# A graph-attention and expert kernel: its first phase rearranged, edge list slices loaded later, loop branches announced

## The edit

Setup: x's first supertile is loaded first, and three more behind the attention vectors; W1 has a semaphore of its own and is worked into its attention columns between the counting steps; what belongs to W2, the router, the biases and the batch norm is loaded by SyncE and worked on in the last supertiles of the phase. Batch-norm vectors come as rows and are transposed. In the loop ScalarE issues the load of x four supertiles ahead, and loads the expert weights one matrix at a time into one staging tile per name. SyncE loads the windows of three groups; the rest it loads in the aggregation, three groups ahead, and VectorE computes `place` there group by group. `Fori` gets `hint_back_edge=True`, in the expert phase too; `spare` ends a loop some turns earlier and writes those turns out.

```diff
-def ring(eng, count, front, back, slots=2):
+def ring(eng, count, front, back, slots=2, spare=0):
...
-    turns = (count - 1) // slots
+    turns = (count - 1) // slots - spare
     if turns > 1:
-        with eng.Fori(1, turns) as k:
+        with eng.bass.Fori(1, turns, engines=[eng.engine], hint_back_edge=True) as k:
...
+def fill_window(sp, v, t, b):
+    first = sp.value_load(v["starts_i"][0:1, bass.ds(t, 1)], min_val=0, max_val=v["E"])
+    sp.dma_start(v["windows"][:, bass.ds(t, 1), :],
+                 v["edge_list"][bass.ds(first, TILE), :].unsqueeze(1)).then_inc(v["window_loaded"][b], 16)
...
-        stage = {n: sb(ctx, f"stage_{n}", [P, NE, KD, FH]) for n in wh}
+        stage = {n: sb(ctx, f"stage_{n}", [P, KD, FH]) for n in wh}
...
         @block.sync
-            def load(i, b, k):
-                wait_count(sp, z_ready, i - 3)
...
-            def fill_windows(i, b, k):
...
-                for j in range(NT // NSUPER):
...
-            ring(sp, NSUPER, load, fill_windows, 4)
+            for i in range(1, 4):
+                load_x(sp, i, i)
...
+            for t in range(WINDOWS_AHEAD * GROUP):
+                fill_window(sp, v, t, t // GROUP)
             for b in range(4):
                 sp.wait_ge(h_stored[b], 16 * (NSUPER // 4))
+            sp.wait_ge(params_loaded, PARAMS)
...
         @block.gpsimd
-            pool.wait_ge(bn_loaded, 320)
...
             ring(pool, NSUPER, power, back, 4)
+            pool.wait_ge(bn_ready, 1)
+            n = 1
+            for l in range(2):
...
         @block.scalar
-            for name in wh:
-                for e in range(NE):
-                    act.dma_start(stage[name][:, e], v[name][e].rearrange("(k p) n -> p k n", p=P)).then_inc(stage_loaded[name], 16)
+            def load_stage(e, q):
+                if not isinstance(e, int) or 0 <= e < NE:
+                    act.wait_ge(stage_used[q], e + 1)
+                    act.dma_start(stage[names[q]][:], v[names[q]][bass.ds(e, 1)].rearrange("e (k p) n -> p (e k) n", p=P)).then_inc(stage_loaded[q], 16)
...
             def evac_zT(i, b, k):
                 act.wait_ge(zTp_ready, i + 1)
+                if not (isinstance(i, int) and i + 4 > last):
+                    load_x(act, i + 4, b)
                 wait_count(act, h_ready, (i - 1) * SUPER)
                 nc.scalar.activation(zT[b % 2][:], zTp[b % 2][:], ACT.Copy).then_inc(zT_ready, 1)
...
+                if b != 1:
+                    load_stage(k - 1 if b == 0 else k, (b - 2) % 4)
                 if in_loop(k) and b < len(names):
                     high_part(k - 1, b)
-            ring(act, NSUPER, evac_zT, evac_h, 4)
+            ring(act, NSUPER, evac_zT, evac_h, 4, 1)
...
         @block.vector
-            dve.wait_ge(params_loaded, PARAMS)
...
             def normalise(i, b, k):
...
+                if isinstance(i, int) and i == last - 1:
+                    second_layer()
...
 # aggregation, SyncE
-            ring(sp, NG, load, stores_later(store, NG, SLOTS), SLOTS)
+            def windows_and_store(g, b, k):
+                if not (isinstance(g, int) and g + WINDOWS_AHEAD >= NG):
+                    sp.wait_ge(v["window_loaded"][b], 16 * GROUP * (k + 1))
+                    for j in range(GROUP):
+                        fill_window(sp, v, (g + WINDOWS_AHEAD) * GROUP + j, b)
+                store_before(g, b, k)
+            ring(sp, NG, load, windows_and_store, SLOTS, 1)
...
 # aggregation, GpSimd
                 wait_count(pool, sums_ready, (g - 2) * GROUP)
+                pool.wait_ge(v["window_loaded"][b], 16 * GROUP * (k + 1))
...
 # aggregation, VectorE
-            nc.vector.scalar_tensor_tensor(out=place[:], in0=windows[:, :, 1], scalar=bad_far[:, 0:1], in1=v["tile_base"][:],
-                                           op0=ALU.add, op1=ALU.subtract).then_inc(place_ready, 1)
...
                 if u == 5:
                     wait_count(dve, sums_ready, (g - 2) * GROUP)
+                    here = bass.ds(g * GROUP, GROUP)
+                    dve.wait_ge(v["window_loaded"][b], 16 * GROUP * (k + 1))
+                    nc.vector.scalar_tensor_tensor(out=place[:, here], in0=windows[:, here, 1], scalar=bad_far[:, 0:1],
+                                                   in1=v["tile_base"][:, here], op0=ALU.add, op1=ALU.subtract).then_inc(place_ready, 1)
+                    dve.wait_ge(place_ready, g + 2)
...
```

More of the change, by code:

```diff
@@ L153, in gnn_ffn @@
         bo3 = sb(top, "bo3", [2 * QUAD + NE, D], F32R)
+        window_loaded = [sem(f"window_loaded{b}") for b in range(WINDOWS_AHEAD)]
         with ExitStack() as tables:
@@ L211, in phase_edges_and_layer1 @@
         W2T = sb(ctx, "W2T", [P, KHID, D // P, P])
-        stage = {n: sb(ctx, f"stage_{n}", [P, NE, KD, FH]) for n in wh}
+        stage = {n: sb(ctx, f"stage_{n}", [P, KD, FH]) for n in wh}
         Wr_sb = sb(ctx, "Wr_sb", [P, KD, NE])
         bo_all = sb(ctx, "bo_all", [2 * QUAD + NE, D])
-        bn = {n: sb(ctx, f"bn_{n}", [P, NE, KH]) for n in
-              ("fb1", "g1", "be1", "m1", "v1", "fb2", "g2", "be2", "m2", "v2")}
+        bn_names = (("fb1", "g1", "be1", "m1", "v1"), ("fb2", "g2", "be2", "m2", "v2"))
+        bn_rows = sb(ctx, "bn_rows", [5 * NE * KH, 2, P])
+        bn_cols = sb(ctx, "bn_cols", [P, 2, 5 * NE * KH])
+        bn = {n: bn_cols[:, l, q * NE * KH:(q + 1) * NE * KH].rearrange("p (e c) -> p e c", c=KH)
+              for l in range(2) for q, n in enumerate(bn_names[l])}
         bnt = sb(ctx, "bnt", [P, NE, KH])
@@ L221, in phase_edges_and_layer1 @@
         set_p = ps(ctx, "set_p", [P, 512])
[L223 to L226, removed]
+        ends_loaded, W1_loaded, params_loaded, bn_loaded, bn_ready = (
+            S(n) for n in ("ends_loaded", "W1_loaded", "params_loaded", "bn_loaded", "bn_ready"))
+        stage_loaded = [S(f"stage_loaded{q}") for q in range(len(wh))]
+        stage_used = [S(f"stage_used{q}") for q in range(len(wh))]
+        const_ready, pairs_ready, list_stored = (S(n) for n in ("const_ready", "pairs_ready", "list_stored"))
         before_ready, before_used, counted, falls_ready, starts_ready = (
             S(n) for n in ("before_ready", "before_used", "counted", "falls_ready", "starts_ready"))
-        window_loaded = S("window_loaded")
+        window_loaded = v["window_loaded"]
         pe_set, att_ready, dve_set = S("pe_set"), S("att_ready"), S("dve_set")
@@ L232, in phase_edges_and_layer1 @@
         h_stored = [S(f"h_stored{b}") for b in range(4)]
-        stats_seen, var_ready, rstd_ready, z_ready, zTp_ready, zT_ready, h_ready, hrow_ready = (
-            S(n) for n in ("stats_seen", "var_ready", "rstd_ready", "z_ready", "zTp_ready", "zT_ready", "h_ready", "hrow_ready"))
+        var_ready, rstd_ready, z_ready, zTp_ready, zT_ready, h_ready, hrow_ready = (
+            S(n) for n in ("var_ready", "rstd_ready", "z_ready", "zTp_ready", "zT_ready", "h_ready", "hrow_ready"))
         stage_split, dve_chain, pool_chain = S("stage_split"), S("dve_chain"), S("pool_chain")
         last = NSUPER - 1
+        EARLY = ECOLS // 4
         names = list(wh)
-        split_in_loop = min(NE, (NSUPER - 1) // 4 - 1)
+        split_in_loop = NE
         assert split_in_loop == (NSUPER - 1) // 4 - 1
@@ L243, in phase_edges_and_layer1, with load_x @@
         expert = lambda t, e: t[:, bass.ds(e, 1)].rearrange("p o k n -> p (o k n)")
-        PARAMS = 16 * (KD + KHID + 2 * HEADS + 2 * (D // P) + 7)
+        PARAMS = 16 * (KHID + 2 * (D // P) + 7)
+        def load_x(eng, i, b):
+            if isinstance(i, int) and i == last:
+                eng.dma_start(xin[b][0:TAIL // SUPER], row_view(x, i, TAIL)).then_inc(x_loaded[b], 16)
+            else:
+                eng.dma_start(xin[b][:], row_view(x, i)).then_inc(x_loaded[b], 16)
         block = ctx.enter_context(nc.Block())
@@ L249, in _ @@
         def _(sp):
+            few = ctx.enter_context(nc.allow_non_contiguous_dma(reason='vectors of parameters, once'))
+            load_x(sp, 0, 0)
             sp.wait_ge(const_ready, 1)
@@ L278, in _ @@
-            ring(sp, NSUPER, load, fill_windows, 4)
-            sp.wait_ge(window_loaded, 16 * NT)
+            sp.wait_ge(att_ready, 1)
+            for h in range(HEADS):
+                c, r = h * CH // P, h * CH % P
+                sp.dma_start(att[r:r + CH, c, HEADS + h:HEADS + h + 1],
+                             v["ad1"][h:h + 1, :].rearrange("o c -> c o")).then_inc(W1_loaded, 16)
+            for i in range(1, 4):
+                load_x(sp, i, i)
+            sp.dma_start(edge_list[E:E + TILE, :].rearrange("(o e) t -> o e t", o=1), pad[:]).then_inc(list_stored, 16)
@@ new lines, in _ @@
+            sp.wait_ge(pairs_ready, 1)
+            sp.dma_start(edge_list[0:E, :].rearrange("(p c) t -> p c t", c=ECOLS), pairs[:]).then_inc(list_stored, 16)
+            for k in range(KHID):
+                sp.dma_start(W2x[:, k, 0:D], v["W2"][k * P:(k + 1) * P, :]).then_inc(params_loaded, 16)
```

(140 more changed lines are left out.)

65 lines of the change are left out of this document (12 added, 53 removed).

## The computation

```python
def _L0_gnn_ref(x, edge_index, W1, att_src1, att_dst1, b1, W2, att_src2, att_dst2, b2):
    ...
    def gat_conv(x, src, dst, W, a_s, a_d, b, heads, ch):
        h = (x @ W).reshape(-1, heads, ch)
        al_s = jnp.einsum('nhc,hc->nh', h, a_s)
        al_d = jnp.einsum('nhc,hc->nh', h, a_d)
        e = jax.nn.leaky_relu(al_s[src] + al_d[dst], NEG_SLOPE)
        ...            # softmax of e over the edges of one dst: alpha
        out = jax.ops.segment_sum(alpha[:, :, None] * h[src], dst, num_segments=N)
        return out.reshape(-1, heads * ch) + b
    ...
    h1 = jax.nn.relu(gat_conv(x, src, dst, W1, att_src1, att_dst1, b1, H, C1))   # 4 heads of 64
    return gat_conv(h1, src, dst, W2, att_src2, att_dst2, b2, 1, OUT)            # 1 head of 256
...
x = x + _L0_gnn_ref(_layernorm(x, axis=-1), edge_index, ...)
# 8 experts of 256x256: relu(bn1(z W1 + b1)), relu(bn2(. W2 + b2)), . Wo + bo, weighted by softmax(z Wr + br)
x = x + _L0_ffn_ref(_layernorm(x, axis=-1)[None], ...)[0]
```

## The kernel as it stood

| | before |
| --- | --- |
| time, median of 3 runs | 3677.22 us (3677.08 to 3678.36) |
| profiled execution, its own time | 3678.43 us |
| span of its profile | 3676.7 us |
| busy: TensorE / VectorE / ScalarE / GpSimd | 3447.7 / 2595.2 / 2189.0 / 744.7 us |
| second phase begins (first instruction behind the first) | 283.65 us |
| TensorE busy in 50 to 100, 200 to 300, 900 to 1000 us | 47.0 of 50, 69.0 of 100, 99.4 of 100 us |
| bytes moved by DMA | 220.05 MB, mean 60 GB/s |

### Its profile

How to read it: one execution, slowest core, us unless ns; L and a number is a source line. 1 busy time by engine, 2 the same in 40 slices (tenths; PEclk the granted TensorE clock), 3 DMA queues, 4 the chain that set the end, 5 groups by cost and what they waited for, 6 DMA issues and landing times.

```text
span 3676.7 us, 61897 instructions
## 1 busy us (share of the span) xinstructions
PE 3447.7 (94%) x19866; PEld 2959.8 (80%) x19866; DVE 2595.2 (71%) x6755; ACT 2189.0 (60%) x3685; POOL 744.7 (20%) x793
## 2 busy tenths in 40 slices
PE   7886888829999999999999999999999999999999
PEld 5665677618888888888888888888888888888888
DVE  6556777737767777777777677767777777777675
ACT  2442444416666666666666666666666666666666
POOL 3434433122111211111121112111211211121110
PEclk9998999959999999999999999999999999999999
DMA  7555555321111100110010011001100110011110
GB/s 198 173 163 148 147 149 149 107 69 41 30 30 42 45 29 29 50 36 29 29 58 29 29 36 51 29 29 40 46 29 29 52 34 29 29 56 30 29 24 13
DMA packets 192165, 220.05 MB, mean 60 GB/s; under 512 B 58140, under 2 KB 166514, under 8 KB 191994
## 3 DMA queue, kind: packets, MB, share of 16 engines
q1 hardware_dynamic: 133194, 125.73, 12.0%
q0 software_dynamic: 28800, 85.56, 7.7%
q10 hardware_dynamic: 30000, 7.07, 0.9%
HBM read 154.97 MB, written 63.32 MB: 59 GB/s over the span
## 4 chain that ended last, share of the span: by engine, by line
PE 67%; ACT 6%; issue 3%; DVE 3%; POOL 0%; DMA 0%; ACTq 0%; DVEq 0%; POOLq 0%
PE e_u L1459 40%; PE e_y L1491 22%; ACT e_h_hi L1215 3%; DVE e_gat L1271 2%; ACT e_msg_hi L1192 1%; ACT e_h L1215 1%; PE e_misc L1408 1%; PE e_misc L1428 1%; PE e_misc L1421 1%; PE e_misc L1448 1%; PE e_misc L1440 0%; PE e_misc L1434 0%; POOL e_gat L1164 0%; DVE e_msg_hi L1267 0%; PE e_misc L1398 0%
## 5 line engine op out<-in xcount | busy, mean ns | idle before, releaser
L1215 ACT ACTIVATE e_h<-e_u,bn_shift,bn_scale 128x512 f32<-128x512 f32 (+1 forms) x1280 | 988.2, 772 | 968.3 <-PE e_u L1459 968.3
L1353 DVE TENSOR_TENSOR e_h_lo<-e_h,e_h_hi 128x512 fp32r<-128x512 f32 (+1 forms) x1280 | 916.7, 729 | 702.9 <-ACT e_h_hi L1215 696.1
L1215 ACT ACTIVATE e_h_hi<-e_u,bn_shift,bn_scale 128x512 fp32r<-128x512 f32 (+1 forms) x1280 | 977.3, 763 | 0.0
L1491 PE MATMUL e_y<-Wo_hi,e_h_hi 128*128 128x256 f32 x2512 | 716.1, 285 | 1.0 <-DVE e_acc L1370 1.0
L1491 PE MATMUL e_y<-Wo_hi,e_h_lo 128*128 128x256 f32 x2512 | 710.0, 283 | 0.0
L1491 PE MATMUL e_y<-Wo_lo,e_h_hi 128*128 128x256 f32 x2512 | 709.9, 283 | 0.0
L1370 DVE SCALAR_TENSOR_TENSOR e_acc<-e_y,e_share,e_acc 128x256 f32<-128x256 f32 x1256 | 526.9, 476 | 51.2 <-PE e_y L1491 50.4
L1155 POOL TENSOR_TENSOR e_rstd<-e_vare,eps_half 128x4 f32<-128x4 f32 x40 | 57.2, 1430 | 2223.4 <-DVE e_vare L1307 2223.4
L1459 PE MATMUL e_u<-e_z_hi,fW_hi 128*128 128x512 f32 (+1 forms) x1280 | 506.1, 395 | 0.1
L1459 PE MATMUL e_u<-e_h_hi,fW_hi 128*128 128x512 f32 (+1 forms) x1280 | 499.1, 390 | 0.0
L1459 PE MATMUL e_u<-e_z_hi,fW_lo 128*128 128x512 f32 (+1 forms) x1280 | 498.6, 390 | 0.0
(11 more groups left out here) (204 smaller groups left out, 4349.9 us busy)
## 6 DMA issues: line engine op xcount, KB each, us to landing
h_table<-hrow POOLq DMA_DIRECT2D x40, 528.0 KB, 3.7
g_own<-h_table SPq DMA_DIRECT2D x20, 1056.0 KB, 10.3
h_table<-g_res SPq DMA_DIRECT2D x20, 1032.0 KB, 7.4
e_own<-h_table SPq DMA_DIRECT2D x40, 516.0 KB, 3.9
xin<-in_x SPq DMA_DIRECT2D x39, 512.0 KB, 3.8
e_xin<-in_x SPq DMA_DIRECT2D x39, 512.0 KB, 4.8
out<-e_acc SPq DMA_DIRECT2D x39, 512.0 KB, 3.2
stage_fW<-in_L_ffn_W ACTq DMA_DIRECT2D x16, 256.0 KB, 6.9
```

The costliest lines, as they stand in the source:

```text
L1215: ins = nc.scalar.activation(o[:, c, 0:w], up[l][:, c, 0:w], ACT.Relu, bias=shift[l][:, e, c:c + 1], scale=scale[l][:, e, c:c + 1])
L1353: nc.vector.tensor_tensor(h_lo[l][e % 2][:, c, 0:w], h[l][:, c, 0:w], h_hi[l][e % 2][:, c, 0:w].bitcast(F32), ALU.subtract).then_inc(lo_re ...
L1491: ins = nc.tensor.matmul(yp[:, j, :], hh[:, c, j * P:(j + 1) * P], ww[:, e, c, :], start=(n == 0), stop=(n == len(terms) - 1))
```

## Timing with the edit

Run time stayed within half a per cent, down by 0.16%.

With the change the kernel takes 3672.4 us (median of 12 runs, 3669.47 to 3676.47) against 3678.09 us (12 runs, 3668.83 to 3681.26) of the kernel before: ratio 0.9984, 95% interval 0.9977 to 0.9992. That is 5.7 us less, where 52 were forecast.

| stretch, from the two traces (us) | before | after | difference | forecast |
| --- | --- | --- | --- | --- |
| start to the first moments | 33.89 | 30.52 | -3.4 | -8 |
| first to last moments (39 steps) | 225.1 | 201.0 | -24.1 | -45 |
| last moments to the first instruction of the aggregation | 24.7 | 38.7 | +14.1 | +4 |
| aggregation, to the first load of the expert phase | 461.7 | 467.2 | +5.5 | -3 |
| expert phase | 2931.3 | 2931.4 | +0.1 | 0 |

A forecast was written before the change was run, and what follows sets the result against it. The prediction took TensorE's 4.43 us step as the first phase's floor, allowing 4.85 per supertile: 3677 - 45 (loop) - 8 (start) + 4 (end) + 5 (place) - 8 (loop returns) = 3625 us, 3600 to 3646 in 8 of 10 cases.

The forecast's parts named there:

- the wait for x would go: First phase: moving x's loads to ScalarE, four buffers in flight, should remove most of VectorE's 68.1 us wait for x.
- I take 4.85: First phase's loop: 4.85 us per supertile forecast, from some 6.0, above TensorE's floor of 4.43; minus 45 us.
- The loop's term: First phase's loop over forty supertiles: forecast to become 45 us shorter, at 4.85 us per supertile.
- Some 6.0 each: First phase before the change: forty supertiles from 40.52 to about 277 us, taken as some 6.0 us per supertile.
- VectorE and GpSimd disturb each other: First phase's loop: one reason given for forecasting 4.85 us per supertile instead of the 4.43 floor; no separate size.
- The start, minus 8 forecast: Before the first moments, at 33.89 us: counting ends near 26, batch-norm chain no longer holds GpSimd; minus 8 us.
- The end, plus 4: First phase's end: the batch-norm chain, with two powers of 2.94 us, now stands behind the last store; plus 4 us.
- plus 5 for the place computation: Aggregation: a place computation per group, 20 times some 0.3 us, costs about 5 us.
- minus 8 for the announced loops: Aggregation: the stall at a loop's return, 2.92 us on VectorE, comes about four times and should shrink; minus 8 us.
- The way to the other side that was named: Slower case, chance 0.03: saturated DMA keeps the step near 6 us, slices disturb 20 groups' gathers; time near 3705 us.
- the expert phase would not move: Expert phase, TensorE over 99% busy: untouched but for its loop branches, given nothing, 0 us.

## Review

### Why the prediction was wrong

The prediction was 3625 us, 3600 to 3646, faster with 0.94; measured were 3672.4 against 3678.1. The direction was right and the size was not: 5.7 us less instead of 52.

The main cause is a new limit in the first phase's loop, which became 24.1 us shorter where 45 were forecast. That the wait for x would go was right: 68.1 us of VectorE became 0.0. The step that failed is the next one, "I take 4.85" us per supertile, from TensorE's 4.43 with a margin for ScalarE's issues and GpSimd; 5.36 were measured in the steady loop, 5.15 over all of it. It treated TensorE as the next limit because it was seen running at 4.43 us in the last supertiles, where no weights are split and no x is issued. In the loop two other things came first. One is a dependency ring over two supertiles: in GpSimd's program the store of h and the low part of a weight stand ahead of the power that z needs, and z leads through the transposes and a projection to the evacuation that a later store waits for. By the trace its steps follow one another with gaps of at most 0.75 us and take 10.76 us, 5.38 per supertile. The other is ScalarE's program order: the issue of x, and often a high part before it, stand ahead of its copy of the transposes and of the evacuations behind that copy, and TensorE stalls inside the projection, 4.22 us instead of 3.73. With SyncE issuing x, the stretch from first to last moments fell from 201.0 to 193.1 us, and the wait of TensorE's weight loads for the evacuation from 18.9 to 3.9 us; with low parts of 4 columns only, the stretch fell to 192.4; with both, to 178.8, or 18.3 to 18.6 us for four supertiles in most of the loop, near four times TensorE's 4.43, or 17.7. Two limits of almost the same length stood one behind the other, so each edit alone shows 8 to 9 us and the two together 22. The Trainium skill, "PSUM — Partial Sum Buffer", section "Engine vs sequencer instructions", says that the queues of ScalarE, VectorE and GpSimd are strictly first in, first out; the trace agrees, with a copy by ScalarE that begins 0.65 us after its input was there, behind another operation and an issue.

The loop's term also started too high. "Some 6.0 each" divides the way from the first transposes to the last store by 40; from moments to moments a step took 5.77 us before (225.1 us for 39), so 4.85 would have given 36 us and not 45. That VectorE and GpSimd disturb each other, a part of the margin, was right: a VectorE operation ahead of the power took up to 1.47 us instead of 0.17 beside a low part. By the trace it cost nothing more, since it ended with the low part, which the power had to wait for anyway.

The start, minus 8 forecast, came to 3.4: the counting was taken to end near 26 us as before, but the attention work was woven into it, VectorE waited 1.91 and 1.27 us for TensorE there, and the last step of the counting ended at 30.58 instead of 26.41 us. The end, plus 4, came to 14.1: that the batch-norm chain would stand behind the last store was right, but plus 4 is less than the chain's two powers alone (5.9 us), and all of its 9.0 us stood there. Put into GpSimd's idle time among the last supertiles, the same chain let the aggregation begin 8.4 us earlier behind the last moments, and the kernel took 3663.6 us (ratio to the kernel before 0.9970, against 0.9984 with the chain at the end; the intervals overlap).

For the aggregation the prediction set plus 5 for the place computation and minus 8 for the announced loops; in the traces the stretch became 5.5 us longer. The second term is the wrong one: with all loops unannounced VectorE's stall at four returns came back (11.5 us against 0.9), but the kernel took 3667.0 us, not more than with them. VectorE waited 11.5 us less for TensorE instead, the groups' time hardly moved, and the ends of the two phases were some 5 us shorter. A wait at one engine was counted as time of the whole. With windows and place as before the change the kernel took 3666.55 us, which fits a cost of some 5 us, but the intervals overlap, and the stretch took 464.0 to 474.5 us in kernels that do the same work in it; so how the 5.5 us divide is not shown.

The way to the other side that was named, transfers that saturate, did not happen: 239 GB/s in the loop after, and 269 with the two limits taken away. That the expert phase would not move was right, 2931.3 and 2931.4 us.

What stays open: 5.7 us of the end's 14.1 that the chain does not explain. Of these 3.2 stand between the last moments and the last store, 21.2 us against 18.0; there the last moments now come 11.1 us ahead of their transposes, 8.8 before. The other 2.5 stand behind the last store. Announced loops have a share, for unannounced the whole end took 35.0 us instead of 38.7; what exactly they add where a phase ends is open too.

### What to carry to other kernels

When a wait is taken away, the next limit need not be the busiest engine; here it was a ring of dependencies through the program orders of several engines. Follow such a ring in the trace from one evacuation to the next, over as many turns as the buffers are deep, before a floor is used as a forecast. Two limits of like length hide each other: 8.0 and 8.7 us for each edit alone, 22.2 for both. An issue on an engine that others wait for costs them time, and the queue of an idle engine was the better place for x's loads; whether the low part would have cost nothing behind the power, no run here tried. Work moved off the start to the end of a phase cost its full length there, 9.0 us, until it was put ahead of the last step that the phase waits for.

### What the runs showed of the hardware

Announcing the loops' returns took fetches of instructions away as well as stalls. The instruction queue `q14` of the kernel after, and then of the same kernel with unannounced loops, over the whole execution (packets, MB, share of 16 engines):

```profile
q14 instruction: 38, 0.31, 0.0%
```

```profile
q14 instruction: 136, 1.11, 0.1%
```

The Trainium skill, "Runtime: NRT & Kernel Launch", section "Instruction fetch mechanics", says that a taken branch to code outside the small instruction buffer has to fetch its target first and stalls. The unannounced traces agree: up to 2.9 and 3.0 us at a return of VectorE's loop in the aggregation, with 135 and 136 packets of instructions in all. I had not expected that losing these stalls would leave the loop's time where it was, nor that the phases would begin later, 7.89 to 8.60 us of empty time with announcements against 5.61 and 6.14 without.

While GpSimd's subtraction of 128x512 elements ran (1.28 us), VectorE's operation on 128x4 elements that began in that time or just before it took 0.72 to 1.47 us instead of 0.17 and ended with it; beside subtractions of 128x4 elements it took 0.17 to 0.32 us.
